# Preparing only batch 0 of x ahead of attention, the other batches inside its first batch

### Which function is being tuned?

```python
xn = (x - mean(x)) / sqrt(var(x) + 1e-5)               # x: (8, 512, 128), over the last axis
qkv = xn @ W_qkv + b_qkv                               # 16 heads of 64
attention = softmax(q @ k.T / sqrt(64))                # per batch and head, 512 x 512
attn = (attention @ v) @ W_out + b_out
for xt in xn:                                          # 8 steps, one per batch: a recurrence
    f = sigmoid(xt @ wf.T + c @ uf.T + bf)
    i = sigmoid(xt @ wi.T + c @ ui.T + bi)
    g = tanh(xt @ wc.T + c @ uc.T + bc)
    c = f * c + i * g
h = tanh(xn @ wo.T + c @ uo.T + bo)                    # with the last c
out = x + attn + h
```

### What was edited?

- The prologue loads, standardises, turns and splits batch 0 of x alone. The raw x lies in AT in place of half of probs and is standardised in place.
- GpSimd standardises batches 1 to 7 (batch 1 in the prologue, the others after the sums of a head pair). TensorE turns batch s + 1 within the gates of recurrence step s, always in bank mx 0; ScalarE and VectorE split it between the gates' other work.
- VectorE takes the moments of batches 1 and 2 in the prologue and those of 3 to 7 in the first stretch; ScalarE takes their square root at its end.
- The low part of the key weights is made by VectorE, the others by GpSimd. The order of loads is x0, query weights, key weights, x1 and x2, value weights, gate weights, W_out, the rest of x. The bias loads are issued by ScalarE.
- In the prologue the query and key projections come first, and the row maxima alternate with the remaining projections, the value products and the turned gate weights; the fold of the value bias into the output bias stands behind the last maximum.

```diff
-            sp.dma_start(x_all[:, 0:2, :, :], data_t[:, 0:2, :, :]).then_inc(ld_x0, 16)
-            sp.dma_start(brow[0:3 * PAIRS, :], b_qkv.rearrange("(c r) -> c r", r=P)).then_inc(ld_b, 16)
-            for i, v in enumerate((b_out, bf, bi, bc, bo, in_c)):
-                sp.dma_start(brow[B_OUT + i:B_OUT + i + 1, :], v.rearrange("(a r) -> a r", a=1)).then_inc(ld_b, 16)
-            for i in W_PARTS:
+            sp.dma_start(x_all[:, 0, :, :], data_t[:, 0, :, :]).then_inc(ld_x0, 16)
+            for i in range(2):
                 sp.dma_start(W_raw[:, i * DIM:(i + 1) * DIM], W_qkv[:, i * DIM:(i + 1) * DIM]).then_inc(ld_W[i], 16)
-            for n in range(2, N, 2):
-                sp.dma_start(x_all[:, n:n + 2, :, :], data_t[:, n:n + 2, :, :]).then_inc(ld_x, 16)
+            sp.dma_start(x_all[:, 1:3, :, :], data_t[:, 1:3, :, :]).then_inc(ld_x[0], 16)
+            sp.dma_start(W_raw[:, 2 * DIM:3 * DIM], W_qkv[:, 2 * DIM:3 * DIM]).then_inc(ld_W[2], 16)
             for i, w in enumerate((wf, wi, wc, wo, uf, ui, uc, uo)):
                 sp.dma_start(w_raw[:, i, :], w).then_inc(ld_w, 16)
             sp.dma_start(WO[:, :, :], Wo_v).then_inc(ld_wo, 16)
+            sp.dma_start(x_all[:, 3:5, :, :], data_t[:, 3:5, :, :]).then_inc(ld_x[1], 16)
+            sp.dma_start(x_all[:, 5:N, :, :], data_t[:, 5:N, :, :]).then_inc(ld_x[2], 16)
 
             def stage_x(n):
-                sp.wait_ge(xl_done, 1 if isinstance(n, int) and n == 0 else N)
+                sp.wait_ge(xl_done, n + 1 if isinstance(n, int) else N)
...
+            def standardise(n):
+
+                pool.wait_ge(rstd_done, 2 if n < 3 else 3)
+                for b in range(TB):
+                    nc.gpsimd.tensor_scalar(x_all[:, n, b, :], x_all[:, n, b, :], mv[:, n, b, 0:1], rstd[:, n, b:b + 1],
+                                            ALU.subtract, ALU.mult).then_inc(xn_done, 1)
+
+            lo_weights(0)
+            lo_weights(2)
+            standardise(1)
...
+                        if first and s + k + 2 < N:
+                            standardise(s + k + 2)
...
+            act.wait_ge(eps_set, 1)
+            nc.scalar.activation(spare[:, 0:1], epst[:, :], ACT.Sqrt)
...
+            deviation(0, 1)
             hi_weights(0)
             hi_x(0)
-            hi_x(1)
             hi_weights(1)
+            hi_state(0, state)
+            for s in range(2):
+                hi_q(s, s, first_q[s])
+            for s in range(2):
+                hi_k(s, s, first_k[s])
             hi_weights(2)
-            for tb in range(TB):
-                evac_v(tb + 1, 0, tb, first_v[tb])
-            deviation(2, N)
-            for s in range(3):
+            deviation(1, 3)
+            for s in range(2, 4):
                 hi_q(s, s, first_q[s])
                 hi_k(s, s, first_k[s])
-
-            for n in range(2, N):
-                hi_x(n)
-                if n >= 6:
-                    k = n - 6
-                    act.wait_ge(gw_tr, k + 1)
-                    nc.scalar.mul(gwH[:, 4 * k:4 * k + 4, :], w_banks[k].rearrange("p (w m) -> p w m", m=P),
-                                  0.5 if k else 1.0).then_inc(gw_hi, 1)
-            hi_q(3, 3, first_q[3])
-            hi_k(3, 3, first_k[3])
+            for tb in range(2):
+                evac_v(tb + 1, 0, tb, first_v[tb])
+            for k in range(2):
+                hi_gates(k)
+            for tb in range(2, TB):
+                evac_v(tb + 1, 0, tb, first_v[tb])
             act.wait_ge(bias_half, 1)
...
+                tanh_gate(s, 0)
+                if s + 1 < N:
+                    hi_x(s + 1)
+                tanh_gate(s, 1)
+                tanh_gate(s, 2)
...
+                    if first and j == 0:
+                        deviation(3, N)
...
             moments(0)
-            inverse_deviation(1, 0, 2)
+            invert(0, 0, 1)
             standardise(0)
-            standardise(1)
             lo_x(0)
-            lo_x(1)
             dve.wait_ge(bias_col, 1)
             nc.vector.tensor_scalar(bhalf[:, :], bcol[:, B_F:B_F + 2], 0.5, None, ALU.mult).then_inc(bias_half, 1)
 
             nc.vector.tensor_scalar(state, bcol[:, IN_C:IN_C + 1].to_broadcast([P, L]), 2.0, None,
                                     ALU.mult).then_inc(state_done, 1)
-            dve.wait_ge(ld_x, 16 * (N // 2 - 1))
-            for m in range(1, N // 2):
-                moments(m)
-            inverse_deviation(2, 2, N)
-            for n in range(2, 6):
-                standardise(n)
-            for s in range(3):
+            lo_weights(1)
+            moments(1)
+            moments(2)
+            lo_state(0, state)
+            for s in range(2):
+                maxima(0, 0, 2 * s)
                 lo_q(s, s, first_q[s])
+                maxima(0, 0, 2 * s + 1)
                 lo_k(s, s, first_k[s])
-            for n in range(2, N):
-                lo_x(n)
-                if n + 4 < N:
-                    standardise(n + 4)
-                if n < 6:
-                    maxima(0, 0, n - 2)
-                if n == 2:
-                    dve.wait_ge(bias_fold, 1)
-                    nc.vector.tensor_tensor(bfin[:, :], st[:, 0, 0, 0:1], bcol[:, B_OUT:B_OUT + 1],
-                                            ALU.add).then_inc(bias_fin, 1)
-                if n == 5:
-                    lo_gates(0)
-                if n == 6:
-                    maxima(1, 1, 0)
+            invert(1, 1, 3)
+            maxima(1, 1, 0)
+            lo_q(2, 2, first_q[2])
+            maxima(1, 1, 1)
+            lo_k(2, 2, first_k[2])
+            maxima(1, 1, 2)
+            lo_gates(0)
+            maxima(1, 1, 3)
+            take_max(0)
             lo_gates(1)
-            for b in range(1, TB):
-                maxima(1, 1, b)
-            take_max(0)
             lo_q(3, 3, first_q[3])
             lo_k(3, 3, first_k[3])
-            lo_state(0, state)
+            dve.wait_ge(bias_fold, 1)
+            nc.vector.tensor_tensor(bfin[:, :], st[:, 1, 0, 0:1], bcol[:, B_OUT:B_OUT + 1], ALU.add).then_inc(bias_fin, 1)
...
                         forget(s)
+                        lo_x(s + 1)
+                        if j == 0:
+                            for m in range(3, 5):
+                                moments(m)
                         admit(s)
                         update(s)
                     if coming:
...
                         forget(s + 1)
+                        if s + 2 < N:
+                            lo_x(s + 2)
                         admit(s + 1)
...
                     divisors(t, s, mx[:, 1, :])
+                    if first and j == 0:
+                        for m in range(5, N):
+                            moments(m)
                     divisors(t + 1, s + 1, mx[:, 0, :] if coming else st[:, 0, 0, :])
+                    if first and j == 0:
+                        invert(2, 3, N)
...
             turn_x(0)
-            turn_x(1)
             pe.wait_ge(xl_done, 1)
-            pe.wait_ge(wl_done, 1)
-            for tb in range(TB):
-                project_v(0, tb, XH[:, 0, :], XL[:, 0, :], first_v[tb])
+            pe.wait_ge(wl_done[0], 1)
+            for s in range(2):
+                project(0, s, 0, q_done, first_q[s])
+            pe.wait_ge(wl_done[1], 1)
+            for s in range(2):
+                project(0, s, DIM, k_done, first_k[s])
+            score_maxima(0, 0, 0)
             pe.wait_ge(bias_col, 1)
-            for s in range(3):
-                wait(pe, v_evac, 2 * s)
-                if s == 2:
-                    pe.wait_ge(xl_done, 2)
-                pe.wait_ge(wl_done, 2)
-                project(0, s, 0, q_done, first_q[s])
-                pe.wait_ge(wl_done, 3)
-                project(0, s, DIM, k_done, first_k[s])
-            for n in range(2, 6):
-                turn_x(n)
-                if n == 4:
-
-                    pe.wait_ge(ld_wo, 16)
-                    pe.wait_ge(q_lo, 2)
-                    for c in range(PAIRS):
-                        last = nc.tensor.matmul(st[:, 0, 0, 0:1], WO[:, c, :], bcol[:, B_V + c:B_V + c + 1],
-                                                start=(c == 0), stop=(c == PAIRS - 1))
-                    last.then_inc(bias_fold, 1)
-            pe.wait_ge(q_lo, 3)
-            pe.wait_ge(k_lo, 3)
-            for m in range(4):
-                score_maxima(0, 0, m)
-                if m < 2:
-                    turn_x(6 + m)
-                if m == 1:
-                    turn_gates(0)
-                    pe.wait_ge(bias_fin, 1)
-                    turn_gates(1)
-            pe.wait_ge(xl_done, 6)
+            project(0, 2, 0, q_done, first_q[2])
+            project(0, 2, DIM, k_done, first_k[2])
+            score_maxima(0, 0, 1)
+            score_maxima(0, 0, 2)
+            pe.wait_ge(q_lo, 1)
+            pe.wait_ge(k_lo, 1)
             project(0, 3, 0, q_done, first_q[3])
             project(0, 3, DIM, k_done, first_k[3])
```

(159 more changed lines are left out.)

### What does the profiler show before the change?

The page is one execution under the profiler, slowest core; times in us unless marked ns, Lnnn a source line. Parts: engine busy times, 40 slices in busy tenths (PEclk is TensorE's granted clock), DMA queues, the critical chain, the costliest instruction groups (busy, mean ns, idle before and its releaser), DMA issues.

```text
span 899.8 us, 14933 instructions
## 1 busy us (share of the span) xinstructions
PE 863.9 (96%) x5429; PEld 548.6 (61%) x5429; DVE 571.2 (63%) x770; ACT 447.9 (50%) x579; POOL 548.6 (61%) x270
## 2 busy tenths in 40 slices
PE   4769999999999999999999999999999999999988
PEld 3545655655666666665666566665666566666643
DVE  6856566565777657774777567764777477774732
ACT  4335545553555545552555555552555455553541
POOL 4024644644777757774777667773777577773774
PEclk9669999999999999999999999999999999999999
DMA  7000000000100001000100000000100000000000
GB/s 234 1 0 1 1 25 1 1 13 1 36 1 1 12 0 35 0 12 0 35 0 13 0 15 21 0 12 0 35 0 12 0 23 12 0 13 1 13 13 12
DMA packets 18635, 13.75 MB, mean 15 GB/s; under 512 B 1298, under 2 KB 16176, under 8 KB 18608
## 3 DMA queue, kind: packets, MB, share of 16 engines
q1 hardware_dynamic: 18608, 13.39, 4.8%
HBM read 6.83 MB, written 2.10 MB: 10 GB/s over the span
## 4 chain that ended last, share of the span: by engine, by line
PE 89%; DVE 6%; ACT 2%; DMA 1%; issue 1%; SPq 1%; DVEq 0%
PE st L757 20%; PE pv L771 12%; PE misc L771 12%; PE st L690 8%; PE mx L738 8%; PE st L763 6%; PE mx L787 6%; PE mx L781 6%; PE pv L690 2%; DVE NM L507 2%; PE misc L673 2%; PE misc L690 2%; ACT probs L360 1%; DMA probs<-in_L_attn_data_dram 1%; DVE KL L493 1%; PE pv L673 1%
## 5 line engine op out<-in xcount | busy, mean ns | idle before, releaser
L507 DVE TENSOR_REDUCE NM<-mx 128x2 f32<-128x1024 f32 x256 | 313.9, 1226 | 163.7 <-PE mx L738 163.7
L360 ACT ACTIVATE probs<-st 128x1024 f32<-128x1024 f32 x256 | 257.3, 1027 | 83.1 <-PE st L763 75.9
L251 POOL TENSOR_TENSOR AT<-AT,RD 128x512 f32<-128x512 f32 x63 | 80.8, 1283 | 221.5 <-DVE RD L525 160.6
L259 POOL TENSOR_TENSOR PSUMK<-probs 128x1024 f32<-128x1024 f32 x64 | 153.6, 2400 | 99.4 <-ACT probs L360 99.4
L265 POOL TENSOR_TENSOR PSUMK<-PSUMK,probs 128x1024 f32<-128x1024 f32 x64 | 152.9, 2390 | 6.1
L272 POOL TENSOR_TENSOR PSUMK<-PSUMK,probs 128x1024 f32<-128x1024 f32 x64 | 152.9, 2389 | 6.1
L771 PE MATMUL misc<-probs,VALL 128*64 128x512 f32 x512 | 129.1, 593 | 0.9 <-DVE DL L472 0.9
L771 PE MATMUL pv<-probs,VALL 128*64 128x512 f32 x512 | 123.5, 601 | 0.7 <-DVE RES L478 0.7
L738 PE MATMUL mx<-KH,QH 64*128 64x512 f32 x512 | 109.1, 421 | 9.2 <-DVE NM L507 8.4
L757 PE MATMUL st<-QH,KH 64*128 64x512 f32 x512 | 105.5, 407 | 0.8 <-ACT probs L360 0.6
L757 PE MATMUL st<-QL,KH 64*128 64x512 f32 x512 | 101.8, 392 | 0.0
(11 more groups left out here) (179 smaller groups left out, 1228.6 us busy)
## 6 DMA issues: line engine op xcount, KB each, us to landing
probs<-in_L_attn_data_dram SPq DMA_DIRECT2D x4, 512.0 KB, 7.5
XSH<-XH SPq DMA_DIRECT2D x8, 256.0 KB, 2.4
XSL<-XL SPq DMA_DIRECT2D x8, 256.0 KB, 2.4
RES<-in_L_attn_data_dram SPq DMA_DIRECT2D x8, 256.0 KB, 2.7
out_dram<-RES SPq DMA_DIRECT2D x8, 256.0 KB, 2.3
probs<-in_L_attn_W_qkv_dram SPq DMA_DIRECT2D x3, 512.0 KB, 4.6
MROW<-TM SPq DMA_DIRECT2D x64, 4.0 KB
WO<-in_L_attn_W_out_dram SPq DMA_DIRECT2D x1, 512.0 KB, 4.7
```

Source lines behind the costliest of these rows:

```text
L259: nc.gpsimd.tensor_tensor(PSUMK[:, s % 2, :, :], e[:, :, 0, :], e[:, :, 1, :], ALU.add).then_inc(sum_part, 1)
L360: nc.scalar.activation(probs[:, s % 2, :, u, :], st[:, u % 2, :, :], ACT.Exp, scale=SCALE).then_inc(exp_done, 1)
L507: nc.vector.tensor_reduce(NM[:, 0:4 * TB].rearrange("p (h a b) -> p h a b", h=2, a=2)[:, :, s % 2, b], mx[:, :, :], AX.X, ALU.max, negate= ...
```

### How long did it take before?

| what | value |
|---|---|
| time, median of 3 | 900.59 us (900.57 to 902.02) |
| profiled execution: its own time | 901.57 us |
| profiled execution: span of the core | 899.8 us |
| granted TensorE clock, mean | 0.98 |
| TensorE (PE) busy | 863.9 us, 96% |
| VectorE (DVE) busy | 571.2 us, 63% |
| GpSimd (POOL) busy | 548.6 us, 61% |
| ScalarE (ACT) busy | 447.9 us, 50% |
| GpSimd, product of two 128x512 tiles (L251) | 1283 ns |

### Faster or slower?

Run time went down by 1.2%.

| what | before | after |
|---|---|---|
| time, median (lowest to highest) of 5 runs | 900.59 us (899.36 to 902.02) | 890.46 us (886.29 to 891.30) |
| profiled execution: its own time | 901.57 us | 886.29 us |
| profiled execution: span | 899.8 us | 884.5 us |
| granted TensorE clock over the span | 0.98 | 0.997 |

The ratio is 0.9876, 95% interval 0.9856 to 0.9896: the change is faster by 10.1 us in the medians. The profiled execution after is the fastest of the five. Their spans follow the granted clock: 884.5 us at 0.997, 887.3 at 0.994, 888.7 at 0.992, 889.1 and 889.5 at 0.990.

The account below looks back on a forecast made before the run. The prediction took the prologue as TensorE and VectorE taking turns and the first batch as bound by TensorE. Its sum was 14 - 4.6 - 1 = 8.4 us less, giving 892.2 us; it predicted 892 us, range 885 to 898 us.

Parts of the forecast that it names:

- nothing overlapped in the old prologue: Prologue before the first score product: TensorE and VectorE take turns, so the scores start only at 56.71 us.
- the first maximum: Prologue: with only batch 0 prepared ahead, the first row maximum comes at about 17 us instead of 34.07.
- the low half of x0 is ready about 1 us sooner: Prologue, ahead of the query and key projections: the low half of x0, at 12.14 us before, comes about 1 us earlier.
- The ladder of maxima: Prologue: the eight row maxima, 34.07 to 54.12 us before, get no shorter; given 23 us, to about 40 us.
- The fold of the bias: Prologue, behind the last maximum: the fold takes up to 3.54 us, so the scores start near 42.5 us.
- the forecast of 42.5: End of the prologue: the scores start near 42.5 us, 14 us earlier than before.
- What comes back: First batch, in stretches bound by TensorE: seven turns of x at 0.66 us each cost 4.6 us.
- the stall: End of the first stretch: moments ahead of a divisor and table loads behind the late square root cost 1 us.
- its case for the other side: Prologue bound by hand-overs at low clock saves only 5 us, added work costs 9: about 904.5 us; chance of slower 0.09.

### Why was the prediction right, and which terms were off?

**The main cause.** Most of the measured outcome, from 900.59 to 890.46 us, is the preparation of batches 1 to 7 leaving the prologue. With that work taken out of the kernel before and its order kept, the time fell to 0.9863 of before and the scores started at 43.53 instead of 56.71 us. The new order brings the rest: with the same work out of the kernel after, the ratio was 0.9833 and the scores started at 38.66 us. That is 12.4 us of 902 with the old order and 15.1 with the new one. The order has several parts (projections, maxima, loads), and which of them counts was not measured. The two intervals, 0.9846 to 0.9881 and 0.9817 to 0.9849, just touch, so the size of this part is uncertain; at about the same mean clock (0.986 to 0.988) the spans differ by about 2 us. Some of the further 4.9 us is the clock, which in the old order fell at about 24 us and in that execution of the new one did not before 39 us. The work that is put into the first batch costs only 3.5 us of the gain.

**The mechanism.** The prediction said that the prologue, in which TensorE and VectorE take turns, becomes shorter, and that the turns of x come back in the first batch, which TensorE bounds. Both hold: the scores start at 38.56 instead of 56.71 us, and the first batch, in which TensorE was busy for 32.96 of 34 us before, grew. That nothing overlapped in the old prologue was too strong. These are its rows of busy time (PE, PEld, DVE, ACT, POOL) with the granted clock behind them: from 20 to 25 us TensorE was busy for 4.49 and VectorE for 4.58 of 5 us.

```profile
20.00:25.00 5.00, 4.49 (x22) 3.29 (x22) 4.58 (x26) 3.20 (x7) 0.00 (x0) 1.00 0.05 17
25.00:30.00 5.00, 2.20 (x14) 1.75 (x11) 5.00 (x13) 2.13 (x5) 0.00 (x0) 0.79 0.00 0
```

In the new prologue, from 20 to 35 us, TensorE was busy for 3.4 to 3.5 of each 5 us and VectorE for 4.2 to 4.9.

**Where the start of the first maximum went.** It was put at about 17 us and came at 19.73. The step that failed is "the low half of x0 is ready about 1 us sooner": it began at 13.03 us, 0.9 us later than before (12.14). The loads of the bias vectors landed at 7.5 us, ScalarE copied them first and only then loaded its table and took the square root that the standardising of x0 needs, at 9.56 us. With the root ahead of that copy it ran at 4.76 us, the first projection came 2.2 us earlier, the first maximum came at 16.68 us, and the ratio to before fell from 0.9876 to 0.9835. The other 0.8 us lie behind the low half: from its start to the first maximum the forecast leaves 5.9 us, and it took 6.7. The query and key projections that lie there started 0.43 us apart, against 0.23 us from 20 us on:

```profile
14.36 0.63 PE L666 MATMUL st<-XH,WL 128*128 128x512 f32 x1
14.79 0.63 PE L666 MATMUL st<-XL,WH 128*128 128x512 f32 x1
...
19.96 0.40 PE L666 MATMUL pv<-XH,WL 128*128 128x512 f32 x1
20.19 0.39 PE L666 MATMUL pv<-XL,WH 128*128 128x512 f32 x1
```

That an instruction waits for data is plain in the source; that another one behind it in the same program waits with it has to be read from the order.

**The ladder of maxima.** This is the term that was mis-sized most. It was given 23 us on the ground that projections, value products and gate weights now lie between the eight maxima. It took 15.9 us (19.73 to 35.64), less than the 20.05 us before and close to the 17.4 us that it took in the old order without the other batches. Most rungs are one maximum of 1.23 us and one evacuation of 0.7 us on VectorE with a hand-over, and TensorE's work between them fits where it waited anyway. Where the clock fell the ladder took longer but still less than 23 us: 18.1 us (20.11 to 38.18) in an execution of the same prologue, and 20.3 us (16.68 to 36.96) in one with the root ahead of the copy, whose clock was 0.64 between 20 and 25 us and 0.50 between 25 and 35.

**The fold of the bias.** It was charged with up to 3.54 us, its length before, and the sum had 2.5 us from the last maximum to the scores; that stretch took 2.92 us. The fold in it took 1.95 us from start to end, with TensorE at 2.4 GHz (granted clock 1.00). A kernel that left out only the moments and square root of batches 3 to 7, which stand in the first batch, has the same prologue; in its execution the clock fell, the same fold took 3.21 us, and the scores started at 42.39 us. That is near the forecast of 42.5, but by errors in both directions in that sum.

**What comes back.** Forecast were 4.6 us for seven turns and 1 us for the end of the first stretch, 5.6 us in all; measured were 3.5 us. A turn was taken at 0.66 us, the time from the start of its first to the end of its last transpose. In a busy TensorE the next product starts before that end, so a turn takes 0.44 us of the chain. This is the chain of waits of the kernel after, around the first turn:

```profile
46.45 1.65 PE pv L688 x6
48.10 0.44 PE mx L677 x4
48.54 1.40 PE mx L688 x6
```

Seven of these would be 3.1 us, and with the stall more than was measured. Without the work for batches 1 to 7 the four stretches of the first batch were 0.64, 1.90, 0.66 and 0.45 us shorter, 3.65 us in all. The stall was sized well: the stretch behind the moments and square root of batches 3 to 7 took 35.8 us, and 34.6 us without them. That leaves about 2.4 us for the seven turns, 0.35 us each, about half of the 0.66 us charged; this is the term of the first batch that was mis-sized. The Trainium skill ("ScalarE: Activation LUTs", section "What ACT_TABLE_LOAD costs") gives about 1283 ns for a table load and about 1380 ns of drain on top. The trace agrees with the first, 1.28 us, and not with the second here: the load that began at 75.30 us ended at 76.58 and the exponential began at 76.62.

**The spread.** The traced executions differ by 15.3 us, the medians by 10.1 us. The traced execution after is the fastest of its five, and the mean granted clock goes with the time: the five spans run from 884.5 us at 0.997 to 889.5 us at 0.990. Where the clock was low in the four that were not traced is not shown. In the execution without those moments, whose clock was 0.54 between 25 and 30 us, the same prologue took 3.8 us more, 0.7 us of it by a later landing of the biases. In the 5 us ahead of the fall TensorE had been busy for 3.42 us; in the execution whose clock held, for 3.43 of the same 5. The Trainium skill ("TensorE: Matmul & The Clock Gate", section "What's actually happening") says that a monitor sets this clock by how busy TensorE has recently been. That the clock moves between 1.2 and 2.4 GHz agrees (granted clock 0.50 and 1.00); why it fell in one execution and held in the other, no run here shows. The forecast spoke of the low clock in its case for the other side, but its sum had no term for it in the new prologue.

So the total of 892 us was near the measured 890.46 partly by compensation: the first maximum came 2.7 us later than forecast, the ladder was 7 us shorter, the cost in the first batch 2.1 us smaller, and four of the five executions, those with a lower mean clock, took 2.8 to 5.0 us more than the traced one.

### What carries over to other kernels?

In a prologue bound by hand-overs, prepare only what the first tile needs; the rest may cost TensorE its issue time in the loop, which goes by the start-to-start time of its instructions and not by their duration from start to end (0.35 to 0.44 against 0.66 us for a turn here). Look at what each engine's program puts ahead of the first critical instruction: one copy that waits for a small, late load put the first projection off by 2.2 us. When medians and one trace disagree by more than their spread should allow, list span and granted clock of every execution before explaining anything else.

### What did the runs show of the hardware?

- **A tiny operation of VectorE waited for GpSimd.** With the square root of batch 0 ahead of the bias copy, the halving of two bias columns took 1.39 us (10.01 to 11.40) instead of the 0.16 us in the kernel after. It ended as GpSimd's subtraction of 9.03 to 11.39 us ended; in the kernel after it began behind that subtraction. The Trainium skill ("SBUF — State Buffer", section "Who interferes with whom") says that VectorE and GpSimd share a pair of ports that one instruction holds to its end, and that a tensor_scalar of VectorE can ask for it. The trace agrees with both. The subtraction for XL of 9.40 us, with one operand in PSUM, ran beside the same GpSimd instruction in its usual 0.69 us.
- **GpSimd's small operations are slow by the piece.** Standardising a 128x128 block took it 794 ns, 3.12 us for the four of a batch, where VectorE took 1.11 us for four. A product of two 128x512 tiles, another operation, took GpSimd 1282 ns: four times the columns for 1.6 times the time. How much of this is a fixed part was not measured. It had the room: 25.87 of 35.80 us busy in the fullest stretch.
- **The clock of one prologue fell in one execution and held in another.** The changed kernel spreads over 5.0 us (886.29 to 891.30), that of before over 2.7 us. Before, the traced prologue stood at half the clock from 28 us until the loop was under way near 62 us, and its executions show clocks of 0.980 to 0.984 only.
- **The profile's clock column does not show the first stretch.** It says 1.00 from the start, but in the kernel after products of 512 columns start 0.43 us apart up to 18.6 us, as they do again at 40 us, where the column falls to 0.50, and 0.23 us apart from 20 us on, where it says 1.00.
